# Layer-1 attention of a two-layer block: the repeated maxima read from PSUM, and half of the router's scatters moved between the products

## The chip, the cores and the metric

The kernel runs on one core of a Trainium2 chip. The metric is the device time of one execution in microseconds (us). The core's engines are PE (matrix multiplication), DVE (vector), ACT (scalar, activation), POOL (GpSimd) and SP (here it only starts DMAs). Each works through its own queue in order; semaphores make one wait for another. Engines compute on SBUF; PE writes its products to PSUM, which DVE and ACT can read and write too.

## What is computed

An input of 16 sequences x 512 tokens x 128 features passes through two layers. Layer 0 is causal attention plus a gated recurrence; layer 1 is attention with relative positions plus a mixture of 8 experts, one expert per token. The change lies in layer 1:

```python
# layer-1 attention: for each token position (512) the 16 sequences attend over "time"; per head n, d = 8
scores = einsum('nqd,nkd->nqk', q, k) + einsum('nqd,qkd->nqk', q, rel_k)   # q . (k + rel_k)
probs  = softmax(scores, axis=-1)
attn   = einsum('nqk,nkd->nqd', probs, v) + einsum('nqk,qkd->nqd', probs, rel_v)
out    = attn @ out_w.T + out_b
# layer-1 experts: each token goes to the expert with the largest router logit
routing_indices = argmax(hidden @ router_w.T, axis=-1)
```

In the kernel "time" is the sequence index, 16 long, and the batch is the 512 tokens of a sequence, so each of 512 x 16 heads has a 16 x 16 score matrix.

## The kernel before, in words

The program is a row of blocks. Each block gives every engine its own list of instructions, written out by hand; a barrier stands between blocks. The block in question does the layer-1 attention and, beside it, the routing: DVE works out for each token a row of a table sorted by expert (`pos`), and POOL scatters the tokens' vectors to these rows of `sorted_x` in HBM by 64 indirect DMAs ("scatters"), each of 128 tokens. The next block loads `sorted_x` and computes the experts.

The attention goes in 16 rounds n = 0..15 (`NCH`), each with 128 of the 512 tokens and 4 of the 16 heads. A round has four quarters q of four queries each, and k = 4n + q counts quarters. For a quarter:

- `shifted_keys` (ACT, line 989): seven activations add the relative-position row to the keys, into a ring of three buffers `KP`.
- the product (POOL, line 965): one elementwise multiplication of queries and keys, 128 x 2048, into a ring of three buffers `PRD`. Product k waits for its keys, and from the fourth on for the scores of product k - 3, which free its buffer.
- `scores` (PE, line 1137): sums the products over the head's features into `psS1`. The scores of a round's first quarter wait until ACT's exponential of the round before has read `psS1`.

When the four quarters' scores are there, DVE's `maxima` (lines 1074 to 1081) takes the largest score: a reduction of `psS1` (this instruction marks the start of a round below, "M1"), a transpose, a reduction over the four key classes to `M2`, a COPY that repeats these 64 values four times into `BC` (line 1078), and a transpose to `M3`. PE subtracts `M3` from `psS1` (line 1178), ACT takes the exponential (line 1010), PE sums the denominators into `psD1` (line 1188), DVE takes reciprocals (line 1108) and multiplies (line 1117). Of the round before, PE spreads probabilities over features (`spread`, line 1149), DVE multiplies them with the values (`values`, line 1095, seven instructions a quarter) and PE sums (`sums`, line 1160). These are interleaved: DVE's order in a round is maxima(n), values(n-1, 0), values(n-1, 1), reciprocal, values(n-1, 2), multiplication, values(n-1, 3). In PE's order the scores of round n+1 stand between the spreads and sums of round n-1. In three rounds (n = 5, 9, 13) the output projection of 128 finished tokens comes in between (lines 1200 and 1113); these are called tails below. After round 15 come three rounds that only finish what is begun, and at their end the fourth projection.

Before its rounds DVE works out the routing (lines 1034 to 1068). It signals `pos_ready` when `pos` is written (line 1062).

Of the kernel before, what the change touches and what calls it, by code (L numbers as in the profile page):

```python
# [15 lines left out]
P = 128  # L16
# [3 lines left out]
NST = S // P  # L20
NH = 16
HD = D // NH
HG = 4
# [7 lines left out]
NTILE = B * NST  # L31
# [73 lines left out]
def program(nc, a, out):  # L105
    with ExitStack() as ctx:
        def sem(name):
            return ctx.enter_context(nc.semaphore(name))

        def sb(where, name, shape, dt=F32):  # L110
            return where.enter_context(nc.sbuf_tensor(name, shape, dt))

        def ps(where, name, shape, dt=F32):
            return where.enter_context(nc.psum_tensor(name, shape, dt))
# [8 lines left out]
        sorted_x = nc.dram_tensor("sorted_x", [NBLK * P, D], F32, kind="Internal").ap()  # L123
# [4 lines left out]
        HX = sb(ctx, "HX", [P, B, NST, D])  # L128
# [8 lines left out]
        pos = sb(ctx, "pos", [P, NTILE], I32)  # L137
# [364 lines left out]
        with nc.Block() as block:  # L502
# [117 lines left out]
            @block.scalar  # L620
            def _(act):
                act.sem_inc(exp_done, 3)
                act.sem_inc(pv_done, 3)
                act.sem_inc(o_evac, 1)

                def body(i, u, has):
                    if has(LAG_S):
                        v = u - LAG_S
                        _, _, c, _ = where(v)
                        w = width(c)  # L630
                        act.wait_ge(st_done, i * NU + (v + 1))
                        act.wait_ge(pv_done, i * (NU // 2) + (v // 2 + 1))
                        for ab in range(2):
                            nc.scalar.activation(PR[:, v % PRING, ab, 0:w], psST[:, (2 * v + ab) % 3, 0:w], ACT.Exp)\  # L634
                              .then_inc(exp_done, 1)
                skewed(act, body)

            @block.vector
            def _(dve):
# [3 lines left out]
                def body(i, u, has):  # L643
                    if has(LAG_O) and (u - LAG_O) % GU == GU - 1:
                        v = u - LAG_O
                        j, (_, g, _, _) = group(i, v), where(v)
                        dve.wait_ge(pv_done, i * (NU // 2) + (v // 2 + 4))
                        if has(LAG_O + 2 * GU):
                            dve.wait_ge(scaled, j - 1)
                        nc.vector.transpose(OB[:, g % 2].rearrange("p q r -> p (q r)"), psO[:, :]).then_inc(o_evac, 1)  # L650
                    if has(0):
                        _, g, c, hp = where(u)
                        dve.wait_ge(s_done, i * NU + (u + 1))
                        for ab in range(2):
                            for qb, c0 in CHUNKS[c]:
                                n = 8 * ab + 4 * hp + qb
                                ins = nc.vector.tensor_reduce(NM[:, g % 2, n:n + 1],  # L657
                                                              psS[:, (2 * u + ab) % 3, c0:c0 + (qb + 1) * P], AX.X, ALU.max,
                                                              negate=True)
                            ins.then_inc(max_done, 1)  # L660
# [192 lines left out]
        pd = ExitStack()  # L853

        def rsb(shape, dt=F32):
            rsb.n += 1
            return sb(pd, f"r{rsb.n}", shape, dt)[:]
# [9 lines left out]
        e_const, e_oh, e_rank, pos_ready, scattered, e_dve = (sem(n) for n in (  # L867
            "e_const", "e_oh", "e_rank", "pos_ready", "scattered", "e_dve"))
# [13 lines left out]
        NAT = rsb([P, 2, P])  # L882
        WO1 = rsb([P, NG, D])
        RKC, RVC = rsb([P, NM1]), rsb([P, NM1])
        M1, T1, M2, BC, M3 = rsb([P, 2, P]), rsb([P, 2, P]), rsb([P, 16, HG]), rsb([P, 16, 4, HG]), rsb([P, 2, P])
        RED = rsb([P, 8, 4])
        psS1, psPB = ps(pd, "psS1", [P, 2, S]), ps(pd, "psPB", [P, 4, S])
        psO1, psD1 = ps(pd, "psO1", [P, 4, P]), ps(pd, "psD1", [P, 2, 2, P])[:, 0]
        psRank, psTot = (psPB[:, n, :].rearrange("p (j e) -> p j e", e=NE) for n in range(2))
        psTR = psO1  # L890

# [17 lines left out]
        with nc.Block() as block:  # L909
# [45 lines left out]
            @block.gpsimd  # L955
            def _(pool):
                for n in range(NCH):
                    for q in range(4):
                        k = 4 * n + q
                        if q == 0:  # L960
                            pool.wait_ge(q1_in[n % 2], 64 * (n // 2 + 1))
                        pool.wait_ge(kp_ready, k + 1)
                        if k >= 3:
                            pool.wait_ge(qk1_done, k - 2)
                        nc.gpsimd.tensor_tensor(PRD[:, k % 3], QR[:, n % 2, 4 * q:4 * q + 4].unsqueeze(2).to_broadcast([P, 4, 4, P]),  # L965
                                                KP[:, k % 3], ALU.mult).then_inc(prod_done, 1)
                pool.wait_ge(pos_ready, 1)
                for j in range(NTILE):
                    pool.indirect_dma_start(sorted_x, bass.IndirectOffsetOnAxis(pos[:, j:j + 1], 0),
                                            HX[:, j // NST, j % NST, :], None).then_inc(scattered, 16)  # L970
                pool.wait_ge(scattered, 16 * NTILE)
# [500 lines left out]
```

## Time and profile before

| | us |
|---|---|
| median of 3 runs | 2009.36 (2009.0 to 2022.34) |
| the profiled execution: its time | 2012.18 |
| the profiled execution: its span, first to last instruction | 2010.4 |
| busy in the span: PE, DVE, ACT, POOL | 1311.8, 1220.2, 815.9, 591.8 |

Times inside the program are read from the profiled execution's trace, counted from the start of its span; 1.8 us of its time lie outside the span.

### The profile page before, as it was taken

The numbers are of one execution on the slowest core, as the hardware profiler recorded it, in microseconds if no ns is written. First come the engines' busy times: TensorE is split into PE (matmuls) and PEld (weight loads), VectorE is DVE, ScalarE is ACT, GpSimd is POOL, SyncE is SP. The second block draws the span as 40 slices with busy tenths as digits, with TensorE's granted clock in tenths as the row PEclk, the third lists the DMA queues.
The fourth block names the chain that finished last, engine by engine and source line by source line (L and its number), as shares of the span: only waits on it lengthen the run. The fifth ranks groups of instructions, "written<-read, shape, count | busy, mean of one in ns | idle before, by whom it ended". The sixth has DMA issues, their size and how long they took to land. (4 is left out here: it accounts for less than half of the span.)

```text
span 2010.4 us, 40386 instructions
## 1 busy us (share of the span) xinstructions
PE 1311.8 (65%) x14048; PEld 710.6 (35%) x14049; DVE 1220.2 (61%) x2693; ACT 815.9 (41%) x1807; POOL 591.8 (29%) x392
## 2 busy tenths in 40 slices
PE   5776646777777677777758703777777760888820
PEld 3333323333333333333335401333333340566610
DVE  5444536777777677777737626898889860344411
ACT  2333322555455455555534423555555300343400
POOL 2333320000000000000024315876777674000056
PEclk8888776888888888888879855888898885999965
DMA  5666682222234322222203340222222113111123
GB/s 183 168 170 179 169 221 55 60 60 60 60 72 84 81 60 60 60 59 60 65 27 111 110 110 21 56 66 59 64 65 67 30 54 121 40 47 46 43 74 101
DMA packets 129628, 165.82 MB, mean 82 GB/s; under 512 B 22352, under 2 KB 111312, under 8 KB 119632
## 3 DMA queue, kind: packets, MB, share of 16 engines
q1 hardware_dynamic: 124816, 150.64, 30.1%
q0 software_dynamic: 4096, 8.40, 1.5%
q10 hardware_dynamic: 576, 4.72, 0.6%
q8 instruction: 112, 1.84, 0.4%
q14 instruction: 28, 0.23, 0.0%
HBM read 86.62 MB, written 72.35 MB: 79 GB/s over the span
## 5 line engine op out<-in xcount | busy, mean ns | idle before, releaser
L657 DVE TENSOR_REDUCE NM<-psS 128x1 f32<-128x512 f32 (+3 forms) x1024 | 429.7, 472 | 187.3 <-PE psS L579 179.7
L634 ACT ACTIVATE BIG<-psST 128x512 f32<-128x512 f32 (+1 forms) x768 | 362.1, 523 | 377.8 <-PE psST L603 376.4
L965 POOL TENSOR_TENSOR BIG<-BIG 128x2048 f32<-128x2048 f32 x64 | 290.6, 4574 | 164.3 <-PE psS L1137 118.6
L570 PE MATMUL psS<-BIG 48*128 48x512 bf16 (+3 forms) x1024 | 165.3, 335 | 210.3 <-DMA BIG<-v_stack 99.4
L552 POOL TENSOR_TENSOR BIG<-BIG 128x128 f32<-128x128 f32 x64 | 26.1, 408 | 714.4 <-DVE BIG L675 714.4
L989 ACT ACTIVATE BIG<-BIG,r 128x128 f32<-128x128 f32 (+3 forms) x448 | 196.0, 526 | 82.4 <-POOL BIG L965 46.8
L1095 DVE SCALAR_TENSOR_TENSOR BIG<-r,psPB 128x128 f32<-128x128 f32 (+3 forms) x448 | 197.7, 513 | 44.9 <-PE psPB L1149 41.5
L614 PE MATMUL psO<-BIG 128*32 128x512 f32 (+3 forms) x2048 | 191.5, 471 | 0.0
L570 PEld LDWEIGHTS psS<-BIG 48*128 48x128 bf16 x1024 | 51.6, 97 | 342.3 <-DVE NM L657 206.2
L597 PE MATMUL psST<-BIG 50*128 50x512 bf16 (+3 forms) x1024 | 155.8, 325 | 12.2 <-DMA BIG<-NP 6.2
L1299 DVE SCALAR_TENSOR_TENSOR BIG<-BIG,psGU 128x352 f32<-128x352 f32 x72 | 37.6, 522 | 169.9 <-ACT BIG L1330 169.9
L1389 POOL DMA_INDIRECT HX<-sorted_y,pos x64 | 60.5, 946 | 257.2 <-DMA sorted_y<-BIG 238.0
L1361 PE MATMUL psGU<-BIG 128*128 x288 | 105.9, 491 | 22.9 <-issue 19.3
L575 PE MATMUL psS<-BIG 64*128 64x128 bf16 x1024 | 114.3, 237 | 0.0
L603 PEld LDWEIGHTS psST<-BIG 64*128 64x128 bf16 x2048 | 97.7, 101 | 32.8 <-issue 12.4
L603 PE MATMUL psST<-BIG 64*128 64x64 bf16 x2048 | 107.9, 198 | 0.0
L1149 PE MATMUL psPB<-BIG,r 32*128 32x512 f32 x512 | 79.3, 690 | 42.5 <-DVE BIG L1095 35.0
L1178 PE MATMUL psS<-r,ident 128*128 128x512 f32 x64 | 52.2, 963 | 81.8 <-DVE r L1081 81.8
L579 PE MATMUL psS<-BIG 64*128 64x64 bf16 x1024 | 100.6, 202 | 0.0
L403 POOL TENSOR_TENSOR OT_all<-BIG,OT_all 128x512 bf16<-128x512 f32 x32 | 41.6, 1321 | 136.4 <-ACT OT_all L329 136.4
L1330 ACT ACTIVATE BIG<-psGU 128x352 f32<-128x352 f32 x72 | 33.4, 463 | 108.1 <-PE psGU L1361 108.1
L361 DVE TENSOR_TENSOR OT_all<-psV,BIG 128x512 f32<-128x512 f32 x16 | 11.1, 691 | 108.0 <-DMA v_stack<-OT_all 108.0
(156 smaller groups left out, 2333.1 us busy)
## 6 DMA issues: line engine op xcount, KB each, us to landing
v_stack<-OT_all SPq DMA_DIRECT2D x16, 1024.0 KB, 4.8
BIG<-v_stack SPq DMA_DIRECT2D x16, 1024.0 KB, 13.4
BIG<-qkv SPq DMA_DIRECT2D x64, 256.0 KB, 4.5
BIG<-q_stack SPq DMA_DIRECT2D x32, 384.0 KB, 6.3
BIG<-k_stack SPq DMA_DIRECT2D x32, 384.0 KB, 9.9
qkv<-BIG SPq DMA_DIRECT2D x48, 256.0 KB, 2.3
q_stack<-OT_all SPq DMA_DIRECT2D x32, 192.0 KB, 2.8
k_stack<-OT_all SPq DMA_DIRECT2D x32, 192.0 KB, 2.8
```

The costliest lines, as they stand in the source:

```text
L570: nc.tensor.matmul(psS[:, (2 * u + ab) % 3, c0:c1], QS[r, s, 2 * g + hp, qb * P:(qb + 1) * P], KS[r, s, 2 * g + hp, 0:(qb + 1) * P], start ...
L575: nc.tensor.matmul(psS[:, (2 * u + ab) % 3, c1 - P:c1], EM[r, 0, :], EM[r, 2, :], start=False, stop=False)
L579: ins = nc.tensor.matmul(psS[:, (2 * u + ab) % 3, c1 - 64:c1], EM[r, 1, :], EM[r, 3, 64:P], start=False, stop=True)
L597: nc.tensor.matmul(psST[:, (2 * v + ab) % 3, c0:c1], KS[r, s, 2 * g + hp, kb * P:(kb + 1) * P], QS[r, s, 2 * g + hp, q0:S], start=True, st ...
L603: ins = nc.tensor.matmul(psST[:, (2 * v + ab) % 3, c0 + 64 * half:c0 + 64 * half + 64], EM[r, 2 + half, :], EM[r, 0, 0:64], start=False, s ...
L614: ins = nc.tensor.matmul(psO[GW * h:GW * (h + 1), q0:S], VG[:, s, kb, HG * g + h, :], PR[:, (v - 1 + h // 2) % PRING, h % 2, c0:c1], start ...
L634: nc.scalar.activation(PR[:, v % PRING, ab, 0:w], psST[:, (2 * v + ab) % 3, 0:w], ACT.Exp)\
L657: ins = nc.vector.tensor_reduce(NM[:, g % 2, n:n + 1], psS[:, (2 * u + ab) % 3, c0:c0 + (qb + 1) * P], AX.X, ALU.max, negate=True)
L965: nc.gpsimd.tensor_tensor(PRD[:, k % 3], QR[:, n % 2, 4 * q:4 * q + 4].unsqueeze(2).to_broadcast([P, 4, 4, P]), KP[:, k % 3], ALU.mult).th ...
L989: ins = nc.scalar.activation(flat_kp[:, at:at + 5 * (w - 1) + 1:5, :], KG[:, n % 4, s0:s0 + w, :], ACT.Identity, bias=RKC[:, col:col + 1])
L1095: ins = nc.vector.scalar_tensor_tensor(flat_p2[:, at:at + 5 * (w - 1) + 1:5, :], VS1[:, n % 4, s0:s0 + w, :], RVC[:, col:col + 1], flat_pb ...
L1361: ins = nc.tensor.matmul(psGU[:, s, c, 0:FI], XBT[:, s, :], GUWf[:, bass.ds(e * (2 * FI) + c * FI, FI)], start=True, stop=True)
```

## The change

`M2` moves from SBUF to PSUM, into the unused half of the bank that holds `psD1`; so the reduction over classes writes PSUM and the COPY that repeats its result reads PSUM. And 32 of the 64 scatters move: two stand behind the four products of each round. POOL's wait for `pos_ready` moves with them, behind the products of round 0. The other 32 stay behind the last round's products.

```diff
-        M1, T1, M2, BC, M3 = rsb([P, 2, P]), rsb([P, 2, P]), rsb([P, 16, HG]), rsb([P, 16, 4, HG]), rsb([P, 2, P])
+        M1, T1, BC, M3 = rsb([P, 2, P]), rsb([P, 2, P]), rsb([P, 16, 4, HG]), rsb([P, 2, P])
...
-        psO1, psD1 = ps(pd, "psO1", [P, 4, P]), ps(pd, "psD1", [P, 2, 2, P])[:, 0]
+        psO1, psDM = ps(pd, "psO1", [P, 4, P]), ps(pd, "psDM", [P, 2, 2, P])
+        psD1, M2 = psDM[:, 0], psDM[:, 1].rearrange("p a x -> p (a x)")[:, 0:16 * HG].rearrange("p (y h) -> p y h", h=HG)
...
                                                 KP[:, k % 3], ALU.mult).then_inc(prod_done, 1)
-                pool.wait_ge(pos_ready, 1)
-                for j in range(NTILE):
+                    if n == 0:
+                        pool.wait_ge(pos_ready, 1)
+                    for j in range(2 * n, 2 * n + 2):
+                        pool.indirect_dma_start(sorted_x, bass.IndirectOffsetOnAxis(pos[:, j:j + 1], 0),
+                                                HX[:, j // NST, j % NST, :], None).then_inc(scattered, 16)
+                for j in range(NTILE // 2, NTILE):
                     pool.indirect_dma_start(sorted_x, bass.IndirectOffsetOnAxis(pos[:, j:j + 1], 0),
                                             HX[:, j // NST, j % NST, :], None).then_inc(scattered, 16)
                 pool.wait_ge(scattered, 16 * NTILE)
```

The lines of the changed kernel are numbered one to five higher. POOL's queue at the block's start, before (`BIG` is the space that holds products, keys and queries; in brackets the semaphores that an instruction waits for):

```order
L965 TENSOR_TENSOR BIG<-BIG 128x2048 [waits kp_ready,q1_in0]
L965 TENSOR_TENSOR BIG<-BIG 128x2048 [waits kp_ready] x2
L965 TENSOR_TENSOR BIG<-BIG 128x2048 [waits qk1_done,kp_ready]
L965 TENSOR_TENSOR BIG<-BIG 128x2048 [waits qk1_done,kp_ready,q1_in1]
L965 TENSOR_TENSOR BIG<-BIG 128x2048 [waits qk1_done,kp_ready] x3
```

The same place on POOL in the changed kernel:

```order
L966 TENSOR_TENSOR BIG<-BIG 128x2048 [waits kp_ready,q1_in0]
L966 TENSOR_TENSOR BIG<-BIG 128x2048 [waits kp_ready] x2
L966 TENSOR_TENSOR BIG<-BIG 128x2048 [waits qk1_done,kp_ready]
L971 DMA sorted_x<-HX,pos 9216x128 [waits pos_ready]
L971 DMA sorted_x<-HX,pos 9216x128
L966 TENSOR_TENSOR BIG<-BIG 128x2048 [waits qk1_done,kp_ready,q1_in1]
L966 TENSOR_TENSOR BIG<-BIG 128x2048 [waits qk1_done,kp_ready] x3
```

Two scatters, the first with the wait for the routing, have come between the products of round 0 and those of round 1; so two scatters stand between each two rounds that follow.

POOL's queue at the block's end, before:

```order
L965 TENSOR_TENSOR BIG<-BIG 128x2048 [waits qk1_done,kp_ready,q1_in1]
L965 TENSOR_TENSOR BIG<-BIG 128x2048 [waits qk1_done,kp_ready] x3
L969 DMA sorted_x<-HX,pos 9216x128 [waits pos_ready]
L969 DMA sorted_x<-HX,pos 9216x128 x63
L909 UNCONDITIONAL_BRANCH [waits scattered]
```

The same place on POOL in the changed kernel:

```order
L966 TENSOR_TENSOR BIG<-BIG 128x2048 [waits qk1_done,kp_ready,q1_in1]
L966 TENSOR_TENSOR BIG<-BIG 128x2048 [waits qk1_done,kp_ready] x3
L971 DMA sorted_x<-HX,pos 9216x128 x2
L974 DMA sorted_x<-HX,pos 9216x128 x32
L910 UNCONDITIONAL_BRANCH [waits scattered]
```

Behind the last product stand 34 scatters where 64 stood.

DVE's maxima in round 0, before (`r` is SBUF):

```order
L1074 TENSOR_REDUCE r<-psS 128x256 [waits qk1_done]
L1075 STREAM_TRANSPOSE r<-r 128x256 [waits d_chain]
L1076 TENSOR_REDUCE r<-r 128x64 [waits d_chain]
L1078 COPY r<-r 128x256 [waits d_chain]
L1081 STREAM_TRANSPOSE r<-r 128x256 [waits d_chain]
```

The same place on DVE in the changed kernel (`psDM` is the PSUM bank of the denominators):

```order
L1079 TENSOR_REDUCE r<-psS 128x256 [waits qk1_done]
L1080 STREAM_TRANSPOSE r<-r 128x256 [waits d_chain]
L1081 TENSOR_REDUCE psDM<-r 128x64 [waits d_chain]
L1083 COPY r<-psDM 128x256 [waits d_chain]
L1086 STREAM_TRANSPOSE r<-r 128x256 [waits d_chain]
```

No instruction has moved on DVE; the reduction's output and the COPY's input have changed place.

## Rows read from the trace of the kernel before

**Rows 1.** All COPYs of line 1078: duration min/median/max in ns, first and last start.

```profile
L1078 DVE COPY r<-r x16: 293/4593/4623, 1241.3 to 1610.2; 128x256 f32<-128x256 f32 x16
```

**Rows 2.** Timeline, rounds 6 to 8: start us, us, engine, instruction, [idle before <-releaser].

```profile
1386.56 1.22 DVE L1074 TENSOR_REDUCE r<-psS 128x256 f32<-128x1024 f32 x1
...
1388.94 0.43 DVE L1078 COPY r<-r 128x256 f32<-128x256 f32 x1
...
1389.91 1.99 PE L1178 MATMUL psS<-r,ident 128*128 128x512 f32 x4 [0.97 <-DVE r L1081]
...
1406.28 1.22 DVE L1074 TENSOR_REDUCE r<-psS 128x256 f32<-128x1024 f32 x1
...
1431.54 1.22 DVE L1074 TENSOR_REDUCE r<-psS 128x256 f32<-128x1024 f32 x1
```

**Rows 3.** Timeline of POOL alone; runs that begin with rounds 1, 7 and 8's last products.

```profile
1252.42 18.07 POOL L965 TENSOR_TENSOR BIG<-BIG 128x2048 f32<-128x2048 f32 x4 [23.28 <-PE psS L1137]
...
1399.56 18.08 POOL L965 TENSOR_TENSOR BIG<-BIG 128x2048 f32<-128x2048 f32 x4 [1.28 <-PE psS L1137]
1424.83 18.10 POOL L965 TENSOR_TENSOR BIG<-BIG 128x2048 f32<-128x2048 f32 x4 [7.18 <-PE psS L1137]
```

**Rows 4.** Timeline, round 5, a tail; the next round starts at 1386.56.

```profile
1353.94 1.22 DVE L1074 TENSOR_REDUCE r<-psS 128x256 f32<-128x1024 f32 x1
...
1356.34 4.59 DVE L1078 COPY r<-r 128x256 f32<-128x256 f32 x1
...
1361.46 3.78 PE L1178 MATMUL psS<-r,ident 128*128 128x512 f32 x4 [5.14 <-DVE r L1081]
```

**Rows 5.** Timeline, the routing and rounds 0 and 1; last, all scans of line 1044.

```profile
1210.79 9.45 POOL L965 TENSOR_TENSOR BIG<-BIG 128x2048 f32<-128x2048 f32 x2
...
1215.32 0.69 DVE L1042 COPY r<-psPB 128x512 f32<-128x512 f32 x1 [3.94 <-PE psPB L1170]
...
1216.04 14.16 DVE L1044 TENSOR_TENSOR_SCAN r<-r 128x64 f32<-128x64 f32 x8
...
1236.95 0.19 DVE L1062 CAST pos<-r 128x64 int32<-128x64 f32 x1
...
1238.97 1.20 DVE L1074 TENSOR_REDUCE r<-psS 128x256 f32<-128x1024 f32 x1
...
1258.15 1.23 DVE L1074 TENSOR_REDUCE r<-psS 128x256 f32<-128x1024 f32 x1 [4.19 <-PE psS L1137]
...
L1044 DVE TENSOR_TENSOR_SCAN r<-r x8: 256/258/4529, 1216.0 to 1229.9; 128x64 f32<-128x64 f32 x8
```

**Rows 6.** Timeline, round 15, the scatters and the start of the experts' block.

```profile
1601.15 4.56 POOL L965 TENSOR_TENSOR BIG<-BIG 128x2048 f32<-128x2048 f32 x1 [1.30 <-PE psS L1137]
...
1605.90 1.21 POOL L969 DMA_INDIRECT sorted_x<-HX,pos  x1 [0.18 <-issue]
...
1607.87 1.22 DVE L1074 TENSOR_REDUCE r<-psS 128x256 f32<-128x1024 f32 x1
...
1609.95 0.95 POOL L969 DMA_INDIRECT sorted_x<-HX,pos  x1 [0.30 <-issue]
1610.25 0.29 DVE L1078 COPY r<-r 128x256 f32<-128x256 f32 x1
...
1655.25 2.29 DVE L1113 TENSOR_TENSOR X<-psPB,X 128x2048 f32<-128x2048 f32 x1 [8.60 <-PE psPB L1200]
...
1685.68 0.95 POOL L969 DMA_INDIRECT sorted_x<-HX,pos  x1 [0.30 <-issue]
1693.61 0.35 SPq L1260 DMA_DIRECT2D BIG<-in_gate_up  x1
```

**Rows 7.** Timeline, the barrier ahead of this block.

```profile
1156.89 0.69 ACT L811 ACTIVATE BIG<-psQKV,b 128x512 f32<-128x512 f32 x1 [0.30 <-PE psQKV L783]
1160.36 1.73 SPq L926 DMA_DIRECT2D r<-in_relk  x4
```

**Rows 8.** Landing times of the DMAs of `sorted_x`.

```profile
DMA to landing us min/median/max: 1.7/2.2/16.7
```

## The prediction

> **What bounds the kernel now.** The page's slices show a hole near the end of the attention: PE, DVE and ACT stand still while POOL works. The timeline of the block's end [rows 6] shows what it is. DVE ends its last instruction at 1655.25 + 2.29 = 1657.5, while the 64 scatters, begun at 1605.90 behind POOL's last product, run one by one until 1685.68 + 0.95; the next block's first DMA starts at 1693.61. So 36 us between DVE's end and the next block belong to POOL alone.
>
> Then I read one round after another by its first instruction, M1. Round 0 starts at 1238.97 [rows 5], round 15 at 1607.87 [rows 6]: 368.9 us for 15 rounds, 24.6 each. They are of two kinds. From 1386.56 to 1406.28 a round takes 19.72 us, from there to 1431.54 it takes 25.26 [rows 2]. In the quick one the COPY of line 1078 took 0.43 us; over all 16 its median is 4.59 and its longest 4.62 [rows 1], as long as a product (18.08 / 4 = 4.52) [rows 3]. With only scatters on POOL the COPY took 0.29 us, in the middle of one (1609.95 to 1610.90) [rows 6]. So a COPY from SBUF to SBUF that meets a running product waits until POOL is through with it. Who sits on the path: in the long round POOL then idles 7.18 us, in the quick one 1.28, each time for the scores that free a product buffer [rows 3]. DVE's chain sets the round, and POOL has 1.3 us to spare in a quick one, 7 in a long one.
>
> The same wait shows ahead of round 0 [rows 5]: of eight equal scans (two inputs in SBUF) the median takes 0.258 us, the longest 4.53, and the eight took 14.16 us while products ran.
>
> **The change, part by part.**
>
> *The COPY from PSUM.* The row beside it is line 1042: a COPY out of PSUM of 512 elements took 0.69 us, begun 0.1 us after round 0's last product could have ended and run beside the product behind it, since the two products from 1210.79 follow without a pause until 1220.24 [rows 5]. Line 1074's reduction out of PSUM, too, takes 1.22 us at 1406.28, with POOL busy from 1399.56 to 1417.64 [rows 2, 3]. So a COPY of 256 elements out of PSUM lies between 0.29 (no wait) and 0.69 us (double size); I take 0.43. The reduction that now writes PSUM has no row; M1, of four times its input, takes 1.22, so it can cost at most some 0.6 us more, and could be no slower. Both lie on DVE, which the next paragraph leaves with 1.3 us to spare, and count as nothing except in tails.
>
> The Trainium skill, VectorE: DVE Perf Modes, speaks against this part: its section "Why PSUM operands drop a tier" says that an operand in PSUM costs a copy its faster mode, and its section on the TRN2 errata gives 58 + half the elements in cycles of 0.96 GHz between SBUF tiles, 120 + all of them from PSUM, here 0.19 against 0.39 us (an estimate by that page). By it an undisturbed round would lose 0.2 us, 3 us in all; the unstalled row says 0.29, so by the rows 0.14.
>
> *The scatters in the rounds.* From the end of the last product (1601.15 + 4.56 = 1605.71) to the fourth scatter (1609.95) are 4.24 us; a scatter further on costs (1685.68 - 1609.95) / 60 = 1.262, so two scatters and the gaps cost 4.24 - 1.26 = 2.98 us [rows 6]; without the first one's extra they would be 2.52. The way back, a product behind a scatter, has no row; I take it as free. POOL's round is then 18.08 + 2.98 = 21.06 us (20.6 by the lower end), against DVE's 19.7 without the stall. So POOL becomes the bound of an ordinary round, with DVE 1.3 us behind it. Queued behind the scatters are the next round's products; their keys and queries are prepared a round ahead, and the scores that free their buffers come 13.0 us after M1 (1399.56 against 1386.56), whereas POOL gets there at 14.3: POOL does not wait for them any more.
>
> *The tails.* Round 5 takes 1386.56 - 1353.94 = 32.62 us [rows 2, 4]. The COPY gives back 4.59 - 0.43 = 4.16. Its subtraction on PE took 3.78 us behind 5.14 us of idling, at a granted clock of half speed (1.2 GHz), against 1.99 in the quick round, where the clock was 2.4 GHz and PE had idled 0.97: 1.8 more. That leaves 26.6; I take 26.5 for each of the three, longer than POOL's 21.06.
>
> *The wait for the routing.* POOL now stops behind round 0's products, at about 1215.3, until `pos_ready`. Behind it are round 1's products, which used to run until 1229 and then wait until 1252.42 [rows 3]. With POOL silent the scans, begun at 1216.04, need not wait: 8 x 0.21 = 1.7 instead of 14.16 us, so `pos_ready` comes at 1237.1 - 12.5 = 1224.7 and M1 of round 0 at 1238.97 - 12.5 = 1226.5. POOL scatters twice and starts round 1 at 1227.7; its fourth product runs from 1241.3 to 1245.8 (the scores that free its buffer come 13.45 after M1, at 1240.0). M1 follows the product's end by 1.2 now (1252.42 + 4.52 to 1258.15), so round 1 starts at 1247.0: 20.5 us for round 0, in place of 19.2. Round 1 ends one POOL round later plus the usual distance of 2 us from product to M1, 21.9.
>
> *The end.* Behind round 15's M1 the other engines need 1657.54 - 1607.87 = 49.7 us [rows 6], which the change leaves alone. POOL, whose last product ends 2 us ahead of that M1, needs 34 x 1.262 + 0.4 = 43.3, and by the 6.98 us from the last scatter's end to the next block (1686.63 to 1693.61) it would release the barrier 48.3 us after M1. So DVE ends last, by a little. From there to the next block I take 2.8 us, the gap at the barrier ahead (1156.89 + 0.69 to 1160.36) [rows 7]: 52.5 us in place of 85.7.
>
> **The sum.** Rounds 0 to 14: 20.5 + 21.9 + 10 x 21.06 + 3 x 26.5 = 332.5 in place of 368.9, so -36.4. The routing: -12.5. The end: -33.2. Together -82. The profiled execution took 2012.18 us, 2.8 more than the median shown; 2012.18 - 82 = 1930.1, and set against the median 1927.4. Nothing behind the barrier changes. I forecast 1928 us, 4.1% faster.
>
> **The rivals.**
>
> *The COPY still waits.* The reduction or the COPY is held by POOL in spite of PSUM; the one row for it overlaps a product only by 0.3 us. Then DVE sets rounds of 25 us, the scatters disappear in POOL's 7 us of idling, and the rounds that were quick (round 1 and those behind the three tails) can now meet a product too: 1.3 + 4 x 4 more. Against it, -12.5 and -33.2 stay: -28, 1981 us.
>
> *DVE still sets the round.* Part of a scatter's 2.98 us is done by something beside POOL's arithmetic, and no more than the 1.28 us of idling is needed: 10 rounds of 19.8, 12.6 less, and 1.5 less in round 1: 1914 us. Against it: the first scatter began 0.18 us behind a product, not beside it.
>
> *Slower: the way back from a scatter.* If POOL begins a product only when its scatters have landed, a round pays for it 15 times. The landing takes 2.2 us in the median, 1.25 beyond the instruction, some 20 us in all, still 1948. The gain of 82 is used up at 82 / 15 = 5.5 us a round. With a landing of 16.7, the longest one of that tensor's DMAs [rows 8], it is 15.7 x 15 = 236 us more: 2164 us. For it: nothing on POOL's other side is shown. Against it: 64 scatters in a row did not wait for one another's landing.
>
> **How the numbers follow.** Forecast with its own spread 0.79, DVE-bound 0.08, the COPY waits 0.08, slower 0.05. The forecast's spread: scatters at 2.52 take off 5.5; rounds at up to 1.25 more with a waited landing add 20; tails 25 to 28 us make -4.5 to +4.5; a barrier gap of 7 instead of 2.8 adds 4; a slower PE clock that costs POOL rounds 0.5 adds 5. Most of these sums stay in 1915 to 1952. With the DVE-bound case below and half the way to the first rival above, the range is 1908 to 1958. This kernel's runs tell 1% from no change, 20 us: faster by more than that are the forecast, the DVE-bound case and the first rival, where 1981 lies 8 us beyond the line, so part of it goes to "same": 0.91, 0.05, 0.04.
>
> **What would show it.** The COPY's median falls from 4.59 to about 0.43 us, with no instance near 4.5. The scans' longest falls to 0.26 and their eight to about 2 us. POOL's idling for scores is near zero in ordinary rounds, whose M1s are 21 us apart, and a pair of scatters takes 3 us from product to product. DVE shows some 1.3 us of idling for PE's scores ahead of M1. The next block starts about 52 us behind round 15's M1, with POOL's last scatter before DVE's last instruction. Wrong would make it: products that are longer behind a scatter, a COPY that still waits, M1s that follow at 24 us, or scatters still running when DVE ends.

## The result and the profile after

The changed kernel takes 1921.51 us (median of four runs, 1919.41 to 1928.66), the kernel before 2011.39 in the same comparison: a ratio of 0.9545 [0.9506, 0.9584], 4.5% faster. The forecast was 1928 us. The profiled execution took 1920.13 us, of which 1918.3 are its span, 92.1 less than before.

First the groups that answer to [rows 1, 5]: all instances of the COPY, of the reduction that now writes PSUM, and of the scans (ns min/median/max, first and last start).

```profile
L1083 DVE COPY r<-psDM x16: 423/425/425, 1229.7 to 1553.3; 128x256 f32<-128x256 f32 x16
...
L1081 DVE TENSOR_REDUCE psDM<-r x16: 612/619/631, 1229.1 to 1552.6; 128x64 f32<-128x256 f32 x16
...
L1049 DVE TENSOR_TENSOR_SCAN r<-r x8: 261/265/291, 1217.0 to 1218.3; 128x64 f32<-128x64 f32 x8
```

No COPY waits: the longest takes 0.425 us where the median was 4.59 [rows 1]. No scan waits either: the longest takes 0.291 us where one took 4.53 [rows 5]. DVE's timeline of the routing and of the first two M1s (now line 1079):

```profile
1216.95 1.57 DVE L1049 TENSOR_TENSOR_SCAN r<-r 128x64 f32<-128x64 f32 x8
...
1225.27 0.19 DVE L1067 CAST pos<-r 128x64 int32<-128x64 f32 x1
...
1227.36 1.20 DVE L1079 TENSOR_REDUCE r<-psS 128x256 f32<-128x1024 f32 x1
...
1248.52 1.23 DVE L1079 TENSOR_REDUCE r<-psS 128x256 f32<-128x1024 f32 x1 [7.83 <-PE psS L1142]
```

The eight scans take 1.57 us in place of 14.16, and `pos` is ready 11.7 us earlier [rows 5]. POOL's timeline at that place shows why, the answer to [rows 3]: it stands still until `pos`, scatters twice, and begins round 1's products.

```profile
1197.37 19.29 POOL L966 TENSOR_TENSOR BIG<-BIG 128x2048 f32<-128x2048 f32 x4 [45.75 <-ACT BIG L994]
1225.77 1.45 POOL L971 DMA_INDIRECT sorted_x<-HX,pos  x1 [9.11 <-DVE pos L1067]
1227.52 0.96 POOL L971 DMA_INDIRECT sorted_x<-HX,pos  x1 [0.30 <-issue]
1228.51 17.95 POOL L966 TENSOR_TENSOR BIG<-BIG 128x2048 f32<-128x2048 f32 x4
```

Not all of the routing's waiting is gone. Ahead of the scans three other instructions of DVE with two inputs in SBUF (128 x 512; lines 1035 to 1039 before, 1040 to 1044 now) still take 4.2 to 4.9 us each beside round 0's products, in both kernels; equal ones later in the routing take 0.69. No run tried to move them.

An ordinary round, on all engines, to be held against [rows 2]:

```profile
1308.23 1.01 POOL L971 DMA_INDIRECT sorted_x<-HX,pos  x1 [0.16 <-issue]
1309.25 1.23 DVE L1079 TENSOR_REDUCE r<-psS 128x256 f32<-128x1024 f32 x1 [0.74 <-PE psS L1142]
1309.54 0.96 POOL L971 DMA_INDIRECT sorted_x<-HX,pos  x1 [0.30 <-PE psS L1142]
1310.52 18.09 POOL L966 TENSOR_TENSOR BIG<-BIG 128x2048 f32<-128x2048 f32 x4
...
1311.65 0.42 DVE L1083 COPY r<-psDM 128x256 f32<-128x256 f32 x1
...
1328.77 1.01 POOL L971 DMA_INDIRECT sorted_x<-HX,pos  x1 [0.16 <-issue]
1329.79 1.22 DVE L1079 TENSOR_REDUCE r<-psS 128x256 f32<-128x1024 f32 x1 [0.73 <-PE psS L1142]
```

POOL works without a hole from 1308.23 to 1329.8, and DVE idles 0.73 us for the scores that POOL's last product lets PE make. The COPY runs in the midst of a product, directly behind two scatters, and takes its 0.42 us. The round is 1329.79 - 1309.25 = 20.54 us. The end, to be held against [rows 6]:

```profile
1550.87 1.22 DVE L1079 TENSOR_REDUCE r<-psS 128x256 f32<-128x1024 f32 x1 [0.15 <-PE psS L1142]
...
1591.56 0.96 POOL L974 DMA_INDIRECT sorted_x<-HX,pos  x1 [0.30 <-issue]
...
1598.77 2.29 DVE L1118 TENSOR_TENSOR X<-psPB,X 128x2048 f32<-128x2048 f32 x1 [8.30 <-PE psPB L1205]
1601.33 0.35 SPq L1265 DMA_DIRECT2D BIG<-in_gate_up  x1
```

The last scatter ends 8.5 us ahead of DVE's last instruction, and the next block begins 1601.33 - 1550.87 = 50.46 us behind round 15's M1, where it was 85.74. The margin is small: in changed_again, a second trace of this kernel, DVE ends 47.7 us behind round 15's M1, and the next block begins 48.61 us behind it, which is 6.98 us after POOL's last scatter, the distance of [rows 6].

### The profile page after: what moved, and what is told of

The parts are those of the page before. It is cut to its first block and busy times, and to the rows that moved or that the text cites. A ratio compares the mean times of both kernels' runs of the same rounds, so it can differ in the third digit from the quotient of the medians.

```text
span 1918.3 us, 40386 instructions
## 1 busy us (share of the span) xinstructions
PE 1295.6 (68%) x14048; PEld 702.8 (37%) x14049; DVE 1165.1 (61%) x2693; ACT 819.0 (43%) x1807; POOL 592.5 (31%) x392
## 5 line engine op out<-in xcount | busy, mean ns | idle before, releaser
L597 PE MATMUL psST<-BIG 50*128 50x512 bf16 (+3 forms) x1024 | 155.9, 325 | 12.5 <-DMA BIG<-NP 6.6
L1366 PE MATMUL psGU<-BIG 128*128 x288 | 106.1, 492 | 22.6 <-issue 21.9
L1142 PE MATMUL psS<-BIG,r 128*32 128x512 f32 x512 | 72.2, 648 | 18.5 <-POOL BIG L966 18.5
```

The source lines that it names most:

```text
L597: nc.tensor.matmul(psST[:, (2 * v + ab) % 3, c0:c1], KS[r, s, 2 * g + hp, kb * P:(kb + 1) * P], QS[r, s, 2 * g + hp, q0:S], start=True, st ...
L1366: ins = nc.tensor.matmul(psGU[:, s, c, 0:FI], XBT[:, s, :], GUWf[:, bass.ds(e * (2 * FI) + c * FI, FI)], start=True, stop=True)
```

## The experiments

The theory: three separate gains, the COPY's wait, the routing's wait, and the scatters that ran alone at the end; POOL's list sets an ordinary round once two scatters are in it, and without them DVE does, at 19.7 us. The rival: the gains are one, so that either half of the change brings most of it. Ten more kernels were run, in three groups; the kernel before, run beside each group, had medians of 2011.1, 2014.5 and 2015.92, and the ratios below are to these. The changed kernel was run again beside the second group (gaps_filled, phase_only, scatters_in_idle) and the third (gaps_mended, scatters_awaited, one_per_round), as changed_again and changed_third:

> The changed kernel itself, on the same chip as the run it is compared with: 1921 us.

> The changed kernel itself, on the same chip, for comparison with gaps_mended: about 1921 us.

Measured: 1921.52 us, 0.9518 [0.9495, 0.954], and 1919.77 us, 0.9535 [0.9509, 0.9561].

### Each half alone

**psum_only** puts all 64 scatters back behind the last product:

```diff
-                    if n == 0:
-                        pool.wait_ge(pos_ready, 1)
-                    for j in range(2 * n, 2 * n + 2):
...
-                for j in range(NTILE // 2, NTILE):
+                pool.wait_ge(pos_ready, 1)
+                for j in range(NTILE):
```

> The maxima over PSUM as in the changed kernel; all 64 scatters behind the last product as before. Theory (three separate gains: the COPY's wait, the routing's wait, the end): only the COPY's wait goes. COPY about 0.42 us in all 16 rounds, ordinary rounds set by DVE at about 19.75 us, tails 26.4, rounds 0 and 1 19.2 and 20.2: 316 us in place of 368.9, the end unchanged at 85.7, the scans' 14.2 us unchanged: 53 us less than before, about 1959 us. Rival (moving the scatters is what freed the COPY, PSUM does nothing): COPY still 4.6 us, 2011 us.

Measured: 1953.96 us, 0.9713 [0.9681, 0.9745]. The COPY's group (busy us, mean ns, idle before) and the next block's first DMA:

```profile
L1079 DVE COPY r<-psDM 128x256 f32<-128x256 f32 x16 | 6.8, 425 | 0.6
...
1634.28 0.35 SPq L1261 DMA_DIRECT2D BIG<-in_gate_up  x1
```

The COPY waits no more, and an ordinary round is 19.73 us, set by DVE; a tail is 25.7 to 26.8. The end is untouched: 85.76 us behind the last M1.

**scatters_only** keeps the scatters in the rounds and puts `M2` back into SBUF:

```diff
-        M1, T1, BC, M3 = rsb([P, 2, P]), rsb([P, 2, P]), rsb([P, 16, 4, HG]), rsb([P, 2, P])
+        M1, T1, M2, BC, M3 = rsb([P, 2, P]), rsb([P, 2, P]), rsb([P, 16, HG]), rsb([P, 16, 4, HG]), rsb([P, 2, P])
...
```

> Two scatters behind each round's products as in the changed kernel; the COPY reads SBUF as before. Theory: the end (-35) and the routing (-11.6) are kept. The COPY still waits for the product that runs, but the two scatters have moved the products: the COPY comes 2.4 us after M1 and meets the round's first product some 2 us after its start instead of at the start of the second, so it takes about 2.5 us in place of 4.6; rounds of about 21.8 us, DVE-bound, tails 28.5; rounds 0 to 14 346 us. About 1942 us. Rival A (each COPY waits a whole product, 4.6 us): rounds of 24 us or more, about 1975 us. Rival B (the COPY's wait is hidden behind POOL's longer round): as the changed kernel, 1921 us.

Measured: 2089.26 us, 1.0379 [1.0344, 1.0414]. It is slower than before, and every expectation missed. POOL's and DVE's timeline of one round:

```profile
1287.32 0.96 POOL L970 DMA_INDIRECT sorted_x<-HX,pos  x1 [0.30 <-issue]
...
1288.30 13.41 POOL L965 TENSOR_TENSOR BIG<-BIG 128x2048 f32<-128x2048 f32 x3
...
1289.25 0.45 DVE L1079 STREAM_TRANSPOSE r<-r 128x256 f32<-128x256 f32 x1
...
1289.73 0.62 DVE L1080 TENSOR_REDUCE r<-r 128x64 f32<-128x256 f32 x1
...
1290.38 11.50 DVE L1082 COPY r<-r 128x256 f32<-128x256 f32 x1
...
1312.80 4.57 POOL L965 TENSOR_TENSOR BIG<-BIG 128x2048 f32<-128x2048 f32 x1 [11.08 <-PE psS L1141]
```

The COPY begins in the first product behind the scatters and ends at 1301.88, 0.17 us after the third product (1288.30 + 13.41). It passed two boundaries between products, where the COPY before got in at the first one. Its median is 11.49 us. Since everything behind it is late, POOL then idles 11 us for the scores, DVE's round is 31 us long, and the rounds 0 to 14 take 499 us in place of 368.9. So the parts don't add: PSUM alone brings 57 us, the scatters alone cost 78, both together bring 90. The rival has fallen, since one half loses; but the theory's three gains aren't separate either. The COPY out of PSUM is what makes scatters between the products pay.

Not every instruction of DVE from SBUF to SBUF is held: the transpose and the reduction just ahead of this COPY take 0.45 and 0.62 us in the same product, and over all rounds, here and in the kernel before, 0.44 to 0.45 and 0.60 to 0.64.

### What each term is worth

**routing_unhelped** begins the scatters behind round 1, so that POOL doesn't stop for the routing:

```diff
-                    if n == 0:
+                    if n == 1:
...
-                    for j in range(2 * n, 2 * n + 2):
+                    for j in range(2 * n - 2, 2 * n) if n else ():
...
```

> The changed kernel, but the scatters begin behind round 1's products (30 in the rounds, 34 at the end), so POOL goes on from round 0 into round 1 without waiting for the routing, as before. Theory (the scans of the routing are faster only because POOL stands still): eight scans take 14.2 us again, round 0 begins 12.5 us later, round 0 takes 19.2 in place of 21.2, the end some 0.8 more: about 1932 us. Rival (that wait is worth nothing, since round 1 starts no earlier): 1921 us.

Measured: 1932.45 us, 0.9619 [0.9577, 0.966]. The scans:

```profile
L1049 DVE TENSOR_TENSOR_SCAN r<-r x8: 257/260/4528, 1211.7 to 1225.6; 128x64 f32<-128x64 f32 x8
```

They wait as before, 14.16 us for the eight, and the kernel is 11 us slower than the changed one. What brings the routing forward is that POOL stands still.

**four_per_round** has four scatters in a round, all 64:

```diff
-                    for j in range(2 * n, 2 * n + 2):
+                    for j in range(4 * n, 4 * n + 4):
...
```

> The changed kernel with four scatters behind each round's products and none left at the end. Theory (POOL sets an ordinary round, the other engines the end): ordinary rounds 20.54 + 2.52 = 23.06 us, rounds 0 and 1 2.5 more each, tails 26.4 as before because POOL idles there, the end unchanged at 50.5: about 33 us more than the changed kernel, 1954 us. Rival (DVE sets the round, scatters hide behind it): about 1921 us.

Measured: 1953.9 us, 0.9703 [0.9674, 0.9732]. From POOL's and DVE's timelines:

```profile
1401.05 18.06 POOL L966 TENSOR_TENSOR BIG<-BIG 128x2048 f32<-128x2048 f32 x4
1419.28 1.01 POOL L971 DMA_INDIRECT sorted_x<-HX,pos  x1 [0.16 <-issue]
...
1424.11 18.05 POOL L966 TENSOR_TENSOR BIG<-BIG 128x2048 f32<-128x2048 f32 x4
...
1443.34 1.22 DVE L1079 TENSOR_REDUCE r<-psS 128x256 f32<-128x1024 f32 x1 [2.79 <-PE psS L1142]
```

Four scatters make POOL's round 1424.11 - 1401.05 = 23.06 us, against 20.54 with two: 1.26 for each one more, and DVE idles 2.8 us for it. With no scatter left at the end the end is 49.5 us, only 1.0 less than in the changed kernel: with 34 scatters behind the last product DVE ended last already.

**one_per_round** has two behind round 0, one behind each later round and 47 at the end:

```diff
-                    for j in range(2 * n, 2 * n + 2):
+                    for j in range(n + (n > 0), n + 2):
...
```

> The changed kernel with two scatters behind round 0's products, one behind each later round's, 47 at the end. Theory (each side has its price): ordinary rounds DVE-bound at 19.73, some 8 us less; but POOL's 48 scatters behind the last product and the 7 us to the next block end some 15 us after DVE: about 1928 us. Rival (POOL's last scatters are hidden): 1913 us.

Measured: 1930.58 us, 0.9574 [0.9538, 0.961]. Round 15's M1 and the next block's first DMA:

```profile
1553.37 1.22 DVE L1079 TENSOR_REDUCE r<-psS 128x256 f32<-128x1024 f32 x1
...
1618.75 0.35 SPq L1265 DMA_DIRECT2D BIG<-in_gate_up  x1
```

The ordinary rounds are DVE's 19.72 again and the rounds 0 to 14 take 318.5 us in place of 323.5, but the end is 65.4: 5.0 gained, 14.9 lost. One scatter lies in DVE's shadow, and the second costs the round 0.8 us. At the end POOL decides: with 48 scatters behind the last product it takes 65.38, with 64 (psum_only) 85.76, so 1.27 for each one.

**gaps_filled** tries for short rounds and a short end: one scatter in each round, and five more ahead of the last product of rounds 6, 10 and 14, where POOL idles for a tail (5.85 us at 1350.44 in the changed kernel):

```diff
...
+                        if q == 3 and n in (6, 10, 14):
+                            scatter(5)
...
+                    scatter(1)
+                scatter(NTILE - done[0])
```

> The changed kernel with the scatters put where POOL idles: one behind each round's products (16), five ahead of the last product of rounds 6, 10 and 14, where POOL waits for the tail's scores (15), 33 at the end. Theory (an ordinary round costs the longer of POOL's list and DVE's 19.73): with one scatter POOL needs 18.1 + 1.2 = 19.3 us, so DVE sets the round at 19.73 in place of 20.54, eight rounds or so; the tails stay at 26.4, since five scatters (6.5 us) fit the 7 us of idling; round 0 1.2 less; end unchanged. About 7 us less than the changed kernel, 1915 us. Rival (POOL's list does not set the round): 1921 us.

Measured: 1927.19 us, 0.9546 [0.9523, 0.9569], 12 above what was expected and 5.7 above changed_again. The rounds are as foreseen, 312.95 us from the first M1 to the last, but the first M1 is late:

```profile
1225.41 1.44 POOL L960 DMA_INDIRECT sorted_x<-HX,pos  x1 [9.10 <-DVE pos L1071]
1226.59 13.76 DVE L1076 TENSOR_SCALAR r<-r 128x72 f32<-128x72 f32 x1
1226.89 13.39 POOL L974 TENSOR_TENSOR BIG<-BIG 128x2048 f32<-128x2048 f32 x3
...
1240.49 1.21 DVE L1083 TENSOR_REDUCE r<-psS 128x256 f32<-128x1024 f32 x1
```

With one scatter behind round 0, POOL is back at its products at 1226.89, and an instruction of the routing that needs 0.26 us, SBUF to SBUF, waits through three of them, though by the trace it begins 0.3 us ahead of the first. In the changed kernel the second scatter holds the products back until 1228.51, and the same instruction, 0.26 us from 1226.95, is through by then.

**gaps_mended** is the same with two scatters behind round 0:

```diff
-                    scatter(1)
+                    scatter(1 if n else 2)
```

> As gaps_filled, but two scatters behind round 0's products as in the changed kernel, so that the routing's last SBUF-to-SBUF instructions (0.26 and 0.18 us in the changed kernel, 13.76 and 0.19 with one scatter) are through before round 1's products begin; 32 scatters at the end. Theory: round 0 begins as in the changed kernel and takes 21.2 us, the other rounds keep gaps_filled's times (DVE-bound, 19.73): rounds 0 to 14 about 317 us in place of 326; about 1912 us. Rival (the 13.76 us were not on the path): as gaps_filled, 1925 us or so.

Measured: 1910.0 us, 0.9486 [0.9458, 0.9513], 9.8 below changed_third; its slowest run (1916.34) is below the fastest of changed_third (1917.34). The first and the last M1, and the next block:

```profile
1222.57 1.21 DVE L1083 TENSOR_REDUCE r<-psS 128x256 f32<-128x1024 f32 x1
...
1540.90 1.21 DVE L1083 TENSOR_REDUCE r<-psS 128x256 f32<-128x1024 f32 x1
...
1591.45 0.35 SPq L1269 DMA_DIRECT2D BIG<-in_gate_up  x1
```

It beats the changed kernel and gaps_filled: 318.33 us from the first M1 to the last, where changed_third needs 325.6, and an end of 50.55, where it has 50.0.

### Why the COPY waited through three products

Two readings of scatters_only stood against each other: P, the place in the round, since POOL's list had grown by two scatters and the COPY met another part of a product; and D, that a scatter directly ahead of the products shuts DVE out. **phase_only** takes the kernel before and gives POOL two multiplications of about a scatter pair's length behind each round's products:

```diff
...
+                    eye4 = ident[:, :].unsqueeze(1).to_broadcast([P, 4, P])
+                    for _ in range(2):
+                        pool.wait_ge(d_dum, made[0])
+                        nc.gpsimd.tensor_tensor(DUM, eye4, eye4, ALU.mult).then_inc(d_dum, 1)
+                        made[0] += 1
```

> The kernel before (COPY out of SBUF, 64 scatters at the end), with two small multiplications on POOL behind each round's products, into a tile that nothing reads, some 2.6 us together: they move the next products against M1 as two scatters would. Theory P (what makes the COPY wait 11.5 us is when it meets the products: in the round's first one, with the next two ready): COPY about 11.5 us, rounds as with the scatters, 130 us more than before, about 2140 us. Theory D (the scatters themselves make it lose its turns): COPY 4.6 us or less, rounds of at most 24.6, at most 2012 us.

Measured: 1996.71 us, 0.9902 [0.9871, 0.9932].

```profile
1297.51 2.15 POOL L973 TENSOR_TENSOR r<-ident 128x512 f32<-128x512 f32 x2
...
1299.62 9.07 POOL L968 TENSOR_TENSOR BIG<-BIG 128x2048 f32<-128x2048 f32 x2
...
1302.09 2.21 DVE L1086 COPY r<-r 128x256 f32<-128x256 f32 x1
```

The products follow the dummy work without a pause, the COPY begins in the first of them, and it is let in at that product's end (1299.62 + 9.07 / 2 = 1304.2), 2.21 us after its start. P has fallen; and a run that begins without a pause is not enough by itself, it takes a scatter ahead of it. That 2.15 us more work for POOL made the kernel 18 us faster is the same wait once more: the COPY now comes 1302.09 - 1299.62 = 2.47 us into a product, where in the kernel before most came at its start, and so waits that much less.

**scatters_in_idle** also starts from the kernel before, and puts two scatters ahead of each round's last product, where POOL idled:

```diff
...
+                        if q == 3 and n:
+                            if n == 1:
+                                pool.wait_ge(pos_ready, 1)
+                            scatter(2)
...
```

> The kernel before (COPY out of SBUF) with two scatters ahead of each round's last product from round 1 on, where POOL waits for scores anyway (30 there, 34 at the end). They leave the products where they are against M1. Theory P (the phase): COPY 4.6 us as before, ordinary rounds unchanged, rounds behind a tail 1.2 more, the end 34 us less: about 1981 us. Theory D (scatters make the COPY lose its turns): COPY 9 us or more, until the run of four products behind the scatters is over, at least 2050 us.

Measured: 2013.12 us, 0.9983 [0.9957, 1.001], between the two. The timeline holds both kinds of round:

```profile
1254.58 0.96 POOL L959 DMA_INDIRECT sorted_x<-HX,pos  x1 [0.30 <-issue]
1255.57 17.91 POOL L975 TENSOR_TENSOR BIG<-BIG 128x2048 f32<-128x2048 f32 x4
...
1263.66 9.97 DVE L1085 COPY r<-r 128x256 f32<-128x256 f32 x1
...
1283.61 0.96 POOL L959 DMA_INDIRECT sorted_x<-HX,pos  x1 [0.30 <-issue]
1284.69 18.08 POOL L975 TENSOR_TENSOR BIG<-BIG 128x2048 f32<-128x2048 f32 x4
...
1293.84 4.56 DVE L1085 COPY r<-r 128x256 f32<-128x256 f32 x1
...
1337.27 0.96 POOL L959 DMA_INDIRECT sorted_x<-HX,pos  x1 [0.30 <-issue]
1338.83 18.08 POOL L975 TENSOR_TENSOR BIG<-BIG 128x2048 f32<-128x2048 f32 x4 [0.61 <-PE psS L1144]
...
1347.99 4.54 DVE L1085 COPY r<-r 128x256 f32<-128x256 f32 x1
```

Where the run of products begins 0.03 us behind a scatter, the COPY waits until the run ends (1263.66 + 9.97 = 1273.63, against 1273.48). Where POOL paused 0.61 us between scatter and product, it waits for one boundary, and so it does where the pause was no more than 0.13 us (1283.61 + 0.96 to 1284.69). The landing of the scatter doesn't decide: the one from 1337.27 lands 3.1 us later, at 1340.3, 1.5 us behind the start of the run that lets the COPY in. So D was narrowed (D2): only a run that begins without a pause behind a scatter shuts the COPY out across products. In this trace all seven runs that begin 0.02 to 0.03 us behind a scatter and meet a COPY do so, and none of the four behind a pause of 0.13 to 0.61 us.

**scatters_awaited** makes that pause in scatters_only: POOL waits for the pair to land.

```diff
+                    pool.wait_ge(scattered, 32 * (n + 1))
```

> scatters_only (COPY out of SBUF, 2089 us) with one wait more: POOL lets the two scatters land before the next round's products begin, some 1.5 to 2.5 us of standing still a round. Theory D2 (a product that begins with no pause behind a scatter starts a run that lets no SBUF-to-SBUF instruction of DVE in until POOL pauses; after a pause the COPY gets in at the first product's end): COPY about 4 us in place of 11.5, ordinary rounds about 23 us in place of 31, about 1960 us, though a wait was added. Rival (any scatter ahead of the products closes POOL to the COPY): COPY 11.5 us, 2090 us or more.

Measured: 1975.57 us, 0.9814 [0.9777, 0.9851].

Two rounds of POOL's and DVE's timelines:

```profile
1402.23 0.29 DVE L1083 COPY r<-r 128x256 f32<-128x256 f32 x1
1404.12 9.05 POOL L965 TENSOR_TENSOR BIG<-BIG 128x2048 f32<-128x2048 f32 x2 [3.89 <-DMA sorted_x<-HX,pos]
...
1500.77 13.55 POOL L965 TENSOR_TENSOR BIG<-BIG 128x2048 f32<-128x2048 f32 x3 [1.35 <-DMA sorted_x<-HX,pos]
...
1501.53 3.90 DVE L1083 COPY r<-r 128x256 f32<-128x256 f32 x1
```

An added wait makes scatters_only 114 us faster. The pauses are 1.35 to 5.83 us long, 51.7 us in 15 rounds. In twelve rounds the COPY takes 0.29 to 0.30 us: it begins inside the pause, as at 1402.23, or, in round 15, with only scatters on POOL. Most of the gain comes from these and says nothing about D2. In the other four it meets the first product of a run of three behind two scatters, as in scatters_only at 1290.38; only the pause ahead of the run is new. There it is let in at the first boundary (1500.77 + 13.55 / 3 = 1505.29, the COPY ends at 1505.43): 3.9 to 4.59 us in place of 11.5. So the pause decides, as D2 has it. What in the pause does it isn't shown: in every one of them POOL waited for a semaphore. The time is 15 us above what was expected; the expectation took 1.5 to 2.5 us a round for the landing, and it took 3.4.

## Why the prediction was right, step by step

**The COPY and the reduction: right.** 0.425 us against the 0.43 taken, within the bounds 0.29 and 0.69. The row behind it was better than the prediction read it: in the trace round 0's last product ends at 1215.75, behind the start of the COPY of line 1042 at 1215.32, so that COPY ran beside products for all of its 0.69 us, not for 0.3. The reduction into PSUM has a median of 0.62 us, as long as into SBUF; nothing was lost there. By the estimate that the prediction drew from the Trainium skill, VectorE: DVE Perf Modes, section on the TRN2 errata, the COPY would take 0.39 us and the loss would be 0.2; the runs show 0.425 and 0.425 - 0.293 = 0.13 [rows 1].

**The routing: right in size.** M1 of round 0 comes 11.6 us earlier (1238.97 to 1227.36) though POOL's first product comes 0.9 later: -12.5, as worked out. routing_unhelped shows that POOL's silence is the cause.

**Rounds 0 to 14: right in mechanism, mis-sized.** 323.5 us in place of the 332.5 worked out. Round 0 took 21.16 (20.5), round 1 20.39 (21.9), the three tails 26.77, 26.81 and 25.69 (26.5 each), and the ten ordinary rounds 20.27 in the mean (21.06). The last are 7.9 of the 9.0 us. Rounds 0 and 1 missed in opposite directions and partly cancel: M1 of round 1 came 2.1 us behind the fourth product and not 1.2, and round 1 was shorter than POOL's 21.06. The tails are right in mechanism: from round 2 on the subtraction on PE takes 1.98 us at a granted clock of 2.4 GHz, with 0.96 to 1.34 us of idling ahead of it, as the prediction assumed. The term that was too dear is the pair of scatters: 2.98 us, read from scatters in a row behind the last product. Between products it is 0.16 + 1.01 + 0.30 + 0.96 + 0.02 = 2.45, under the lower end of 2.52 even, since the first scatter takes 1.01 us there and not 1.21, and the way back is 0.02. Besides, POOL doesn't set all of these rounds: at the end of two of the ten, which took 19.79 and 19.72 us, DVE doesn't idle at all ahead of the next M1. changed_again and changed_third need 326.3 and 325.6 us, with ordinary rounds of 20.45 and 20.39 in the mean, so the forecast was 6 to 9 us too long here.

**The end: right, with one part too dear.** DVE's last instruction ends 50.2 us behind M1 (49.7 taken) and POOL's last scatter 41.7, as worked out (41.3). The barrier took 0.27 us (1601.06 to 1601.33), not the 2.8 read at another barrier [rows 7]: 50.46 against 52.5. That DVE ends last held in this execution and not in changed_again, where the end was 48.61.

**The sum.** -12.5 - 45.4 - 35.3 = -93.2; with the block's start 0.9 later and 0.2 behind it, the span is 92.1 less, 10 more than the 82 forecast. The two large misses, in the rounds and at the end, go the same way, so neither hid the other.

**The rivals.** "DVE still sets the round" (1914) holds for the two rounds named above, and not for the others. "Slower: the way back" didn't happen: 0.02 us; its lower price, 1.25 us a round, was too small, since a waited landing costs 3.4 in scatters_awaited. "The COPY still waits" didn't happen, but scatters_only shows what it would have been, and its price was wrong in sign: the prediction took the wait as one product's, 4.6 us, and gave 1981; it is three products', and 2089. That rival, not the way back, was the case on the slower side.

**Left open.** Why a scatter directly ahead of a run of products shuts DVE out until POOL pauses. The Trainium skill, SBUF — State Buffer, "Who interferes with whom", has the engine that came first hold the port pair that DVE and POOL share for a whole instruction. The waits of the kernel before, 4.59 us for products of 4.52, agree [rows 1, 3]; the 11.5 and 13.76 us over three products don't follow from it. The runs show when it happens, not what does it.

## What to carry to other kernels

A move whose cost depends on a wait elsewhere should be priced with and without that wait: here the same 32 scatters gain 33 us where DVE reads PSUM (psum_only against the changed kernel) and lose 78 where it reads SBUF. Work moved into another engine's list is free only up to the slack of that list, one scatter of two here, and pays most in idle stretches that the trace shows by name. A COPY, a scan or a TENSOR_SCALAR of DVE from SBUF to SBUF that meets POOL's products should be looked for wherever POOL's list changes, since gaps_filled lost at one such place what it had won elsewhere; transposes and reductions were not held here.

## What was not expected of the hardware

- A COPY of 0.29 us took 11.5 us, and a TENSOR_SCALAR of 0.26 took 13.76, beside products that follow a scatter by 0.04 us or less. With 0.13 us and more between scatter and product, or behind other POOL work without a pause, the COPY got in at the next boundary between products, after 4.59 us at most.
- A product can begin 0.02 us behind a scatter, which lands later: POOL waited 1.35 to 5.83 us for the landing of a pair in scatters_awaited.
- A COPY of 128 x 256 out of PSUM takes 0.425 us, beside a running product or not; out of SBUF 0.293 where nothing is in its way.
- A transpose of 128 x 256 and a reduction of 128 x 256 to 128 x 64, both from SBUF to SBUF, took 0.44 to 0.45 and 0.60 to 0.64 us in all rounds of the kernel before and of scatters_only, beside products too.
